# Upper and lower parts of two weight matrices on ScalarE and GpSimd, zero products on TensorE before the first transfer, and a new order of work on every engine

### Which function is being tuned?

```python
# x: (16, 64, 256) f32; ctx: (16, 256, 256) f32
x = x + diff_cross_attention(layernorm(x), ctx)   # 8 heads of 2 x 16, q, k, v projections, 
                                                  # softmax(a) - lambda * softmax(b), head norm, @ Wo.T
x = x + two_causal_self_attention_layers(layernorm(x))  # 16 query heads, 4 key heads, rope, qk norm
x = x + mixture(layernorm(x))                     # groups of 16 rows, 16 experts x 4 slots:
#   logits = x @ controller; perm = (logits == max over the 16 rows of the group)
#   sel = perm^T x; inner = relu(sel @ f1 + bias); inter = inner @ f2; out = perm inter
```

### What does the change do?

Five things are changed. The upper part of the key weights is made by ACT and the lower part by POOL, where DVE made both; the same holds for the value weights after their centring. ACT takes the logarithm and the root of tile 0 ahead of the rounding of ctx. Once the presets are written, PE runs 70 products of 128x128 zeros into a bank before it waits for the constants, and four `kept_warm` products of identity rows between tile 0's queries and its keys. The order of work is new on PE, ACT, DVE and POOL in `first_turns`, `turn` and `last_turns`, with waits to match, and most entries of `ROOM` have other banks. In the drain, the first part's `contract` calls (but one) and `scatter` calls stand later, and `kept_warm` is called once, in another place, where it was called twice. The diff below is cut: the reordered lists of `turn` and `last_turns` of ACT, DVE and POOL and much of PE's are left out.

```diff
@@ -90,18 +90,18 @@
 STAGES = 5
 FIRST, LAST = 2, 7
 ROOM = {
-    "probs0": 2, "scores0": 4, "probs1": 0, "scores1": 6, "probs2": 1, "scores2": 6,
-    "probs3": 2, "scores3": 2, "values_of": 5, "sums": 4, "spread": 6, "cross_out": 0,
-    "h_t0": 1, "qkv0": 5, "q_t0": 0, "k_t0": 5, "self0": 4, "self_of0": 4,
-    "o_t0": 6, "self_probs0": 0, "self_out0": 1, "h_t1": 1, "qkv1": 0, "q_t1": 3,
-    "k_t1": 4, "self1": 2, "self_of1": 5, "o_t1": 5, "self_probs1": 2, "self_out1": 5,
-    "xf_t": 1, "logits": 1, "perm_t": 7, "sel0": 0, "sel1": 6, "xn_t": 1,
-    "queries": 1, "keys0": 0, "keys1": 7, "values0": 4, "values1": 6, "max0": 0,
-    "max1": 2, "max2": 2, "max3": 0, "nm_t": 2, "fold": 5, "f1A0": 7,
-    "f1A1": 2, "f1A2": 6, "f1A3": 0, "f2A0": 2, "f2A1": 2, "f2A2": 4,
-    "f2A3": 6, "out0": 1, "out1": 4, "out2": 4, "out3": 5, "f1B0": 2,
-    "f1B1": 3, "f1B2": 4, "f1B3": 6, "f2B0": 0, "f2B1": 2, "f2B2": 4,
-    "f2B3": 6, "out4": 4, "out5": 7, "out6": 6, "out7": 0,
+    "probs0": 2, "scores0": 4, "probs1": 0, "scores1": 2, "probs2": 1, "scores2": 6,
+    "probs3": 2, "scores3": 2, "values_of": 5, "sums": 4, "spread": 0, "cross_out": 1,
+    "h_t0": 1, "qkv0": 1, "q_t0": 4, "k_t0": 5, "self0": 4, "self_of0": 5,
+    "o_t0": 0, "self_probs0": 1, "self_out0": 0, "h_t1": 0, "qkv1": 0, "q_t1": 3,
+    "k_t1": 2, "self1": 2, "self_of1": 6, "o_t1": 6, "self_probs1": 0, "self_out1": 3,
+    "xf_t": 0, "logits": 0, "perm_t": 4, "sel0": 7, "sel1": 1, "xn_t": 6,
+    "queries": 0, "keys0": 6, "keys1": 7, "values0": 6, "values1": 1, "max0": 0,
+    "max1": 4, "max2": 2, "max3": 2, "nm_t": 5, "fold": 0, "f1A0": 6,
+    "f1A1": 1, "f1A2": 0, "f1A3": 1, "f2A0": 6, "f2A1": 4, "f2A2": 6,
+    "f2A3": 4, "out0": 2, "out1": 6, "out2": 5, "out3": 2, "f1B0": 2,
+    "f1B1": 7, "f1B2": 7, "f1B3": 7, "f2B0": 0, "f2B1": 2, "f2B2": 4,
+    "f2B3": 6, "out4": 5, "out5": 0, "out6": 1, "out7": 3,
 }
 
...
 
+            def key_weights_lower():
+                for c in range(DC):
+                    last = g.tensor_tensor(xk_lo[:, c, :], xk_w[:, c, :], xk_hi[:, c, :].bitcast(F32), ALU.subtract)
+                last.then_inc(S["xk_parts"], 1)
+
+            def value_weights_lower():
+                for c in range(DC):
+                    last = g.tensor_tensor(xv_lo[:, c, :], xv_w[:, c, :], xv_hi[:, c, :].bitcast(F32), ALU.subtract)
+                last.then_inc(S["xv_parts"], 1)
+
...
@@ -389,10 +400,14 @@
                 g.tensor_tensor(xf_lo, xf[:, :], xf_hi.bitcast(F32), ALU.subtract).then_inc(S["s_xflo"], 1)
 
             def first_turns():
+                pool.wait_ge(S["xk_upper"], 1)
+                key_weights_lower()
                 pool.wait_ge(S["k_ctx_hi"], 1)
                 ctx_lower()
                 pool.wait_ge(S["k_qrest"], 1)
                 queries_lower()
+                pool.wait_ge(S["xv_upper"], 1)
+                value_weights_lower()
                 pool.wait_ge(S["k_ctx_hi"], 2)
                 ctx_lower()
                 pool.wait_ge(S["k_qrest"], 2)
@@ -401,74 +416,71 @@
                 spread_and_eps()
 
...
 
+            def key_weights_upper():
+
+                act.wait_ge(S["w_k"], 16)
+                a.copy(xk_hi[:, :, :], xk_w).then_inc(S["xk_upper"], 1)
+
+            def value_weights_upper():
+                a.copy(xv_hi[:, :, :], xv_w).then_inc(S["xv_upper"], 1)
+
             def log_variance(i, sem):
...
@@ -577,66 +597,66 @@
                 a.copy(slot_out[0][:, 4 * j:4 * j + 2, :].rearrange("p h d -> p (h d)"), two_banks(f"f2A{j}")[:, 0, :]).then_inc(S["e_cp_a"], 1)
 
             def first_turns():
-                act.wait_ge(S["ctx_in"], 32)
-                ctx_upper()
+                key_weights_upper()
                 act.wait_ge(S["k_mv"], 2)
                 log_variance(0, "k_rstd")
                 act.wait_ge(S["k_rstd"], 1)
                 root(0, "k_rstd")
+                act.wait_ge(S["ctx_in"], 32)
+                ctx_upper()
                 act.wait_ge(S["k_xnT_mm"], 1)
                 xn_turned()
                 act.wait_ge(S["k_q_mm"], 1)
                 queries_upper()
                 act.wait_ge(S["k_key_mm"], 1)
                 keys_upper(0)
-                act.wait_ge(S["k_key_mm"], 2)
-                keys_upper(1)
                 act.wait_ge(S["k_mv"], 4)
                 log_variance(0, "k_rstd")
                 act.wait_ge(S["k_rstd"], 3)
                 root(0, "k_rstd")
+                value_weights_upper()
+                act.wait_ge(S["k_key_mm"], 2)
+                keys_upper(1)
+                act.wait_ge(S["k_xnT_mm"], 2)
+                xn_turned()
                 act.wait_ge(S["k_val_mm0"], 1)
                 values_out(0)
+                act.wait_ge(S["lam_steps"], 2)
+                lambda_exp()
+                act.wait_ge(S["ctx_in"], 64)
                 act.wait_ge(S["k_val_mm1"], 1)
-                values_out(1)
-                act.wait_ge(S["k_xnT_mm"], 2)
-                xn_turned()
-                act.wait_ge(S["ctx_in"], 64)
                 ctx_upper()
-                act.wait_ge(S["k_q_mm"], 2)
-                queries_upper()
                 act.wait_ge(S["c_st_mm1"], 1)
                 cross_probs(1)
...
 
-                dve.wait_ge(S["xv_centred"], 2 + DC)
-                v.tensor_copy(xv_hi[:, :, :], xv_w).then_inc(S["xv_centred"], 1)
-                dve.wait_ge(S["xv_centred"], 3 + DC)
-                v.tensor_tensor(xv_lo[:, :, :], xv_w, xv_hi[:, :, :].bitcast(F32), ALU.subtract).then_inc(S["xv_centred"], 1)
-
-            def key_weights():
-
-                dve.wait_ge(S["w_k"], 16)
-                v.tensor_copy(xk_hi[:, :, :], xk_w).then_inc(S["xk_parts"], 1)
-                dve.wait_ge(S["xk_parts"], 1)
-                v.tensor_tensor(xk_lo[:, :, :], xk_w, xk_hi[:, :, :].bitcast(F32), ALU.subtract).then_inc(S["xk_parts"], 1)
-
             def mean_variance(i, tile, measured, done):
...
@@ -1255,293 +1262,289 @@
 
 
             def first_turns():
-                key_weights()
                 mean_variance(0, 0, "k_mv", "k_mv")
                 dve.wait_ge(S["k_rstd"], 2)
                 normalised(xn[:, :], 0, 0, "k_xn")
                 centre_values()
                 dve.wait_ge(S["k_qup"], 1)
+                queries_rest()
                 queries_masked()
-                queries_rest()
+                dve.wait_ge(S["w_x"], 16)
+                mean_variance(0, 1, "k_mv", "k_mv")
                 dve.wait_ge(S["k_khi"], 1)
                 keys_lower(0)
-                dve.wait_ge(S["w_x"], 16)
-                mean_variance(0, 1, "k_mv", "k_mv")
+                dve.wait_ge(S["k_rstd"], 4)
+                normalised(xn[:, :], 0, 1, "k_xn")
+                dve.wait_ge(S["k_max_mm2"], 1)
+                largest(2)
                 dve.wait_ge(S["k_max_mm0"], 1)
                 largest(0)
+                dve.wait_ge(S["k_max_mm3"], 1)
+                largest(3)
                 dve.wait_ge(S["k_max_mm1"], 1)
                 largest(1)
-                dve.wait_ge(S["k_rstd"], 4)
-                normalised(xn[:, :], 0, 1, "k_xn")
...
@@ -1953,58 +1964,65 @@
                 pe.wait_ge(S["w_q"], 16)
                 pe.wait_ge(S["k_xnT"], 1)
                 queries()
+                pe.wait_ge(S["k_xnT"], 1)
+                pe.wait_ge(S["w_csth"], 16)
+                kept_warm("keys0", 4)
                 pe.wait_ge(S["k_ctx_lo"], 1)
                 keys(0)
                 keys(1)
-                pe.wait_ge(S["k_klo0"], 1)
+                pe.wait_ge(S["k_qhi"], 1)
+                pe.wait_ge(S["k_khi"], 1)
+                max_scores(2)
                 max_scores(0)
+                pe.wait_ge(S["k_xn"], 2)
+                turn_xn()
                 pe.wait_ge(S["k_khi"], 2)
+                pe.wait_ge(S["k_nmax2"], 1)
+                max_scores(3)
                 max_scores(1)
+                pe.wait_ge(S["xv_parts"], 1)
+                pe.wait_ge(S["k_xnT"], 2)
                 values(0)
                 pe.wait_ge(S["k_nmax0"], 1)
-                max_scores(3)
-                pe.wait_ge(S["k_nmax1"], 1)
-                max_scores(2)
                 values(1)
-                pe.wait_ge(S["k_nmax3"], 1)
-                turn_xn()
                 pe.wait_ge(S["w_csth"], 16)
                 pe.wait_ge(S["k_nmparts"], 2)
                 turn_maxima()
-                pe.wait_ge(S["k_xnT"], 2)
                 queries()
                 pe.wait_ge(S["k_nm"], 1)
-                pe.wait_ge(S["k_qlo"], 1)
                 scores(1)
+                scores(0)
+                pe.wait_ge(S["k_vx0"], 1)
+                scores(2)
+                pe.wait_ge(S["c_probs1"], 1)
...
@@ -2158,123 +2177,119 @@
                 self_out(1)
                 pe.wait_ge(S["h_second"], 7)
                 turn_h(1)
-                expand(0, 3)
-                pe.wait_ge(S["e_re"], 1)
+                pe.wait_ge(S["s_perm"], 15)
+                turn_choice(4)
```

(254 more changed lines are left out.)

1096 lines of the change are left out of this document (505 added, 591 removed).

### What does the profiler show before the change?

One profiled execution on the slowest core, in us unless ns is written; L12 is line 12 of the kernel. 1 busy time (PEld: TensorE's weight loads), 2 busy tenths in 40 slices (PEclk: granted clock), 3 DMA queues, 4 the chain that ended last, 5 costly groups with the idle time before them and its releaser, 6 DMA issues.

```text
span 319.0 us, 10086 instructions
## 1 busy us (share of the span) xinstructions
PE 289.2 (91%) x4423; PEld 233.1 (73%) x4423; DVE 225.8 (71%) x462; ACT 170.1 (53%) x430; POOL 91.7 (29%) x148
## 2 busy tenths in 40 slices
PE   0689999999999999999999999899999978788935
PEld 0568878787887888787888787788788746465825
DVE  2785664875995998499849894997474699963162
ACT  1236467558547763965495659445844664533100
POOL 1424231325214430533062324301411130436000
PEclk9999999999999999999999999999999999999998
DMA  7999501002001100100020000000064000001002
GB/s 210 323 397 372 180 13 58 2 2 69 2 0 32 38 3 2 68 3 2 0 68 2 2 2 0 6 2 0 2 209 125 2 2 3 0 18 51 4 0 70
DMA packets 14332, 18.72 MB, mean 59 GB/s; under 512 B 1105, under 2 KB 13905, under 8 KB 14033
## 3 DMA queue, kind: packets, MB, share of 16 engines
q1 hardware_dynamic: 14288, 18.08, 17.0%
HBM read 17.02 MB, written 1.05 MB: 57 GB/s over the span
## 4 chain that ended last, share of the span: by engine, by line
PE 77%; DVE 16%; ACT 2%; DMA 2%; issue 2%; SPq 1%; POOL 0%; DVEq 0%; ACTq 0%
PE bank L1754 12%; PE bank L1832 8%; PE bank L1817 8%; PE bank L1762 7%; PE bank L1772 5%; PE bank L1748 5%; PE bank L1916 5%; PE bank L1878 4%; PE bank L1867 4%; DVE nmax L1130 4%; DVE sel_room L1231 3%; PE bank L1810 3%; PE bank L1793 3%; PE bank L1938 2%; PE bank L1782 2%; PE bank L1904 2%
## 5 line engine op out<-in xcount | busy, mean ns | idle before, releaser
L1130 DVE TENSOR_REDUCE nmax<-bank 128x4 f32<-128x1024 f32 x32 | 37.7, 1218 | 6.5 <-PE bank L1793 6.3
L370 POOL TENSOR_TENSOR ctx_lo<-f_w,ctx_hi 128x256 fp32r<-128x256 f32 x32 | 23.2, 754 | 57.9 <-ACT ctx_hi L518 57.9
L356 POOL TENSOR_TENSOR rot_s<-raw,cst 128x160 f32<-128x160 f32 x32 | 20.2, 654 | 27.1 <-ACT raw L542 26.9
L494 ACT ACTIVATE probs<-bank 128x1024 f32<-128x1024 f32 x24 | 24.3, 1014 | 5.3 <-PE bank L1817 4.6
L1754 PE MATMUL bank<-qkv_w,hn_t 128*128 128x384 f32 x64 | 23.2, 491 | 0.5 <-ACT hn_t L527 0.5
L383 POOL TENSOR_TENSOR room<-room 128x256 f32<-128x256 f32 x8 | 5.8, 727 | 60.0 <-ACT room L500 46.5
L363 POOL TENSOR_TENSOR q_lo<-room,cst 128x256 fp32r<-128x256 f32 x32 | 18.8, 617 | 10.3 <-DVE room L1115 10.3
L1817 PE MATMUL bank<-q_hi,k_hi 64*128 64x256 f32 x128 | 20.6, 319 | 0.0
L1772 PE MATMUL bank<-xv_hi,ctx_hi 128*128 128x256 f32 x64 | 19.5, 305 | 0.0
L1193 DVE TENSOR_TENSOR q_bd<-bank,cst 128x1024 f32<-128x1024 f32 x16 | 18.9, 1216 | 0.5 <-PE bank L1748 0.5
L1166 DVE TENSOR_TENSOR rot_c<-raw,cst 128x320 f32<-128x320 f32 x16 | 9.9, 627 | 13.0 <-ACT raw L542 12.9
(11 more groups left out here) (161 smaller groups left out, 832.7 us busy)
## 6 DMA issues: line engine op xcount, KB each, us to landing
f_w<-in_ctx_t SPq DMA_DIRECT2D x16, 256.0 KB, 3.0
f_room<-in_f SPq DMA_DIRECT2D x1, 4096.0 KB, 16.0
f_w<-in_f SPq DMA_DIRECT2D x1, 2560.0 KB, 11.2
f_w<-in_f SPq DMA_DIRECT2D x1, 1536.0 KB, 9.1
out<-x_all SPq DMA_DIRECT2D x8, 128.0 KB, 1.9
x_all<-in_x SPq DMA_DIRECT2D x1, 896.0 KB, 9.8
csth<-in_const_h SPq DMA_DIRECT2D x1, 672.0 KB, 7.1
sel_room<-in_lqkv SPq DMA_DIRECT2D x1, 384.0 KB, 6.7
```

Source lines behind the costliest of these rows:

```text
L356: last = g.tensor_tensor(rot_s[l][:, :, to], src[:, :, fr], sin, ALU.mult)
L370: last = g.tensor_tensor(ctx_lo[:, c, s], ctx_s[:, c, s], ctx_hi[:, c, s].bitcast(F32), ALU.subtract)
L494: a.activation(probs[ROOM[f"probs{i}"]][:, :, :], two_banks(f"scores{i}"), ACT.Exp, scale=HD ** -0.5).then_inc(S[f"c_probs{i}"], 1)
L1130: v.tensor_reduce(nmax[:, 4 * i:4 * i + 4], two_banks(f"max{i}").rearrange("p v (a s) -> p (v a) s", a=2), AX, ALU.max, negate=True).then_ ...
```

### What were the times without the change?

| | before |
|---|---|
| median time, 3 runs | 320.46 us (319.94 to 321.31) |
| profiled execution: its time, its span | 320.89 us, 319.0 us |
| PE busy, PE weight load busy | 289.2 us (91%), 233.1 us |
| DVE busy | 225.8 us (71%) |
| ACT busy | 170.1 us (53%) |
| POOL busy | 91.7 us (29%) |
| POOL, rest of ctx (L370): 32 pieces, four for each tile | 754 ns each |
| mean granted TensorE clock | 0.995 |
| chain that ended last, by engine | PE 77%, DVE 16%, ACT 2%, DMA 2%, issue 2% |

### What did the forecast say?

The prediction took TensorE to bound the kernel for most of its span, with only the start and drain able to move: 3.0 us plus 1.3 us gives 4.3 us, so 316.2 us, range 312.0 to 320.0 us.

### What happened to the run time?

New time over old: 0.9905, so faster.

The kernel after took 317.17 us (median of 4 runs, 316.78 to 317.63). The kernel before, timed beside it, took 320.2 us (4 runs, 319.6 to 321.31). The ratio is 0.9905, with a 95% interval of 0.9881 to 0.993: 3.0 us faster. The profiled execution took 317.37 us, its span 315.5 us.

A forecast was written before the change was run, and what follows sets the result against it.

The forecast's parts named there:

- The middle: 80 to 120 us: TensorE busy 39.99 us of 40 bounds the kernel, so a new order can give nothing.
- The start: Tile 0's queries and keys: keys start about 1.5 us earlier and take 1.5 us less; 3.0 us counted.
- GpSimd's rest of ctx at 11.7 us: At the start: queries end before GpSimd has ctx's rest, estimated at 11.7 us, so keys start earlier than 13.18.
- The products of zeros: At the start: zero products should take away TensorE's slowness in its first microseconds (queries 2.05 us against 0.95 later).
- The weights: At the start: VectorE loses four weight instructions, but its row maxima are only shifted; no separate gain counted.
- The drain: After 240 us: contractions moved into TensorE's idle gaps may give 1 to 2 us, counted as 1.3 us.
- The way to the other side: Five repeated turns: new waits idle TensorE 1.5 us each, ending at 323.7 us; slower by over 0.5% has chance 0.09.

### Why was the prediction right in the total and where its terms were off?

The main cause of the measured 3.0 us is a shorter start, made of two gains of similar size, against a cost of the new order. With the products of zeros left out, the weights split on VectorE again and ctx rounded ahead of the layernorm, the new kernel took 322.26 us, 2.1 us more than the old one (ratio 1.0086, interval 1.0056 to 1.0116). With only the products of zeros left out it took 319.39 us: the weights on ScalarE and GpSimd and the layernorm ahead of ctx bring 2.9 us. With the 70 products too it is the new kernel, 317.17 us: they bring 2.2 us. In the old kernel the products alone brought 1.75 us (318.36 against 320.11 us, ratio 0.9947, 0.9927 to 0.9967). Without the products nothing of the 3.0 us could be told from zero (ratio 0.999, 0.9968 to 1.0011), but only because 2.9 us of gain and 2.1 us of cost nearly cancel.

In the profiled executions the gain of 3.5 us (spans 319.0 and 315.5) adds up as follows. The step in which VectorE gathers tile 0's row maxima came 3.7 us earlier. The middle, from there to the same step of the last tile, took 0.5 us longer. The drain up to the last four slot turns (VectorE's transposes of the mixture's results) took 0.2 us less, the last scatters behind them 0.8 us more, and what follows the scatters 0.9 us less. That the total came near, 316.2 us forecast and 317.17 measured, is in part luck: the start gave more than was counted and the drain less.

The middle: nothing to gain there. This held, with a small loss. TensorE was busy 39.64 us of the 40 from 80 to 120 us, as it had been 39.99. Between the two gathered maxima it took 193.8 us in the old kernel and 194.3 us in the new one.

The start: 3.0 us, half from keys that start 1.5 us earlier, behind GpSimd's rest of ctx at 11.7 us, and half from faster keys. The keys started at 11.67 us instead of 13.18 (1.5 us as forecast) and took 2.76 us instead of 4.49 (1.7 instead of the forecast 1.5). The moment at which they started fits partly by luck. The rounding of ctx began 0.5 us earlier than in the old kernel's trace because ctx had landed earlier, the rest was ready at 11.26 us, and the keys waited for the kept-warm products ahead of them (products of identity rows that nothing reads), which the forecast did not count. Nor was it the layernorm that set the queries: it was ready at 6.5 us, and the products of zeros held TensorE until 8.90 us. Whether fewer of them would do was not tried.

The products of zeros do work as forecast. The queries took 2.05 us in the old kernel's start and 0.95 us for the next tile, so TensorE ran at about half its rate in its first microseconds, though the granted clock in the rows reads 1.00 there; with the products of zeros ahead of them the same queries took 1.13 us. The Trainium skill, in "TensorE: Matmul & The Clock Gate", section "Part 1: The HAM clock gate", says that the default state is the throttled one and that activity releases it. The trace agrees with that: 2.05 us without work ahead of the queries and 1.13 us with it. The Trainium skill warns on the same page, under "Seeing it yourself", that clock events in a trace of this chip can be unreliable. The rows agree: they show a granted clock of 1.00 where the queries took 2.05 us instead of 0.95.

The weights: "VectorE loses four instructions on the weights, but the row maxima that follow are its own chain and are only shifted." This counted the hand-over to ScalarE and GpSimd as nothing. That was too little. With the products of zeros in place, TensorE waits for VectorE at the start. With the weights split on VectorE again, the new kernel had its first maxima 1.5 us later; 0.7 us of it came from the value weights, which landed later in that execution, and 0.8 us is left for the splitting. TensorE then waited (busy 0.60 us of 2), its granted clock read 0.63 and 0.52 in the next two windows of 2 us, and the value products took 4.55 us instead of 3.06. The time was 318.26 us against 317.17, with overlapping intervals of the two ratios.

The drain: 1.3 us from contractions in idle gaps. This is the step that failed. The stretch from the last gathered maxima to the last slot turns was 88.1 us long before and 87.9 us after (305.21 - 217.1 and 301.78 - 213.9), a gain of 0.2 us, and the last scatters then took 6.30 us instead of 5.50. The new order puts four turns of slots on VectorE close behind each other, TensorE is left with 4.20 us of work in 8, the clock falls to 0.50 and the first two scatters take 3.64 us. With 14 further products that nothing reads put into those gaps, the clock stayed at 1.00 there, these scatters took 2.07 us, the stretch took 86.4 us, 1.7 us less than before, and the kernel 315.6 us: 1.6 us less. So a clock that fell ate what the drain had been forecast to give. The last scatters come behind 4.66 us in which VectorE alone works, and the clock is low there too (0.62 and 0.53 in the windows from 304 to 312 us). Filling products were not tried there: VectorE reads all eight PSUM banks in that stretch, and a filling product would have no bank to write to.

The way to the other side: repeated turns that each lose 1.5 us to new waits. It did not come to pass in that size, but the new order does cost something. It cost 2.1 us without the three parts of the start, and the trace of that kernel shows 1.8 us of it up to the last slot turns: 0.4 us up to the first gathered maxima, 1.1 us from there to the last, and 0.3 us in the drain. How much of it is the order, the banks or the kept-warm products was not run.

### What carries over to other kernels?

Give TensorE work from the first moment, also work on zeros while the first transfers land; the useful matmuls behind it then run faster (queries of 1.13 us instead of 2.05 here). A change whose sum is near zero can hold a gain and a cost of 2 us or more each: undo its parts one after another before you call one of them the cause. After that, look at where TensorE is half idle later on: an order that bunches another engine's work pays twice, once for the wait and once for the slow matmuls after it, and a few idle products may buy that back. When a slow start is made fast, ask which engine's list becomes the limit, and shorten that one in the same change.

### What did the runs show of the hardware that was not expected?

The clock fell from 1.00 to the lower level after a stretch in which TensorE was still busy for half of the time (4.20 us of 8 in the drain, its longest single wait there 1.8 us), and at the start of the new kernel with the weights split on VectorE after one in which it was busy 0.60 us of 2. Besides the waits themselves, the matmuls behind them cost more: 1.6 us in the drain (3.64 against 2.07) and 1.5 us at the start (4.55 against 3.06).

The same 128 matmuls of the last scatters took from 5.11 to 6.57 us in the eight kernels, which all end with the same 4.66 us of waiting (old kernel 5.50, new one 6.30, and 6.28, 6.57, 6.43, 5.11, 5.51 and 6.40 us in the six variants). The granted clock fell within that wait or behind it in every one, at different points. Which point it is was not steered here, and it makes the end of this kernel uncertain by more than 1 us; a change at the start can be given back there or seem to gain there.

The same transfers land at different times from one execution to the next. In the eight traces the first part of ctx landed between 6.8 and 7.9 us, with the same transfers issued ahead of it, so the start of a single trace can be off by 1 us from this alone.
